# Selecting products shared with GpSimd, right halves kept by VectorE, and a router for four groups at once

**Profiler page.** One profiled execution on the slowest core, in us unless ns is written; L12 is line 12 of the kernel. 1 busy time (PEld: TensorE's weight loads), 2 busy tenths in 40 slices (PEclk: granted clock), 3 DMA queues, 4 the chain that ended last, 5 costly groups with the idle time before them and its releaser, 6 DMA issues.

```text
span 417.6 us, 8680 instructions
## 1 busy us (share of the span) xinstructions
PE 408.6 (98%) x2947; PEld 332.7 (80%) x2947; DVE 313.4 (75%) x733; ACT 248.9 (60%) x552; POOL 190.2 (46%) x194
## 2 busy tenths in 40 slices
PE   8999999999999999999999999999999999999996
PEld 5668788888899999999999998885665756657564
DVE  6997999997976766665666654859678786787855
ACT  3996566475356565556556554238467484674955
POOL 4410079701764454454445105637566575765110
PEclk9999999999999999999999999999999999999999
DMA  8999200000365655556565423312232232322102
GB/s 247 372 389 360 78 0 2 1 2 9 100 195 160 171 158 164 156 174 164 149 181 158 107 76 99 89 51 65 79 111 88 64 115 74 117 88 64 50 27 76
DMA packets 37290, 50.44 MB, mean 121 GB/s; under 512 B 4504, under 2 KB 30496, under 8 KB 37248
## 3 DMA queue, kind: packets, MB, share of 16 engines
q1 hardware_dynamic: 29904, 31.76, 22.6%
q0 software_dynamic: 6480, 17.70, 16.0%
q10 hardware_dynamic: 864, 0.43, 0.4%
HBM read 32.18 MB, written 17.69 MB: 119 GB/s over the span
## 4 chain that ended last, share of the span: by engine, by line
PE 83%; DVE 9%; ACT 5%; DMA 1%; issue 1%; ACTq 0%; DVEq 0%
PE bank L1181 17%; PE bank L1183 16%; PE bank L1182 16%; PE bank L1456 13%; PE bank L1471 6%; PE bank L1345 4%; PE bank L1384 2%; PE bank L1383 2%; PE bank L1365 2%; ACT xtr L482 2%; PE bank L1422 2%; ACT xtT L496 2%; DVE hsl L802 1%; DVE hsf L795 1%; DMA xres<-in_x 1%
## 5 line engine op out<-in xcount | busy, mean ns | idle before, releaser
L419 POOL DMA_INDIRECT xg<-kept,perm x71 | 68.5, 965 | 82.9 <-PE bank L1345 49.9
L1456 PE MATMUL bank<-h,wg 128*128 128x512 fp8e4 x256 | 61.9, 380 | 0.2 <-ACT ff L662 0.2
L426 POOL DMA_INDIRECT ga<-slots_out,slot x32 | 32.2, 1005 | 37.6 <-SPq L358 21.2
L1181 PE MATMUL bank<-w13h,xgl 128*128 x142 | 48.9, 344 | 0.1
L1003 DVE TENSOR_TENSOR hrl<-bank,hrh 128x256 fp32r<-128x256 f32 (+1 forms) x36 | 15.2, 421 | 44.2 <-ACT hrh L601 44.2
L1456 PEld LDWEIGHTS bank<-h,wg 128*128 128x128 fp8e4 x256 | 22.6, 98 | 31.5 <-ACT ff L662 12.5
L1183 PE MATMUL bank<-w13h,xgh 128*128 x142 | 45.5, 320 | 0.0
L1182 PE MATMUL bank<-w13l,xgh 128*128 x142 | 45.5, 320 | 0.0
L660 ACT ACTIVATE gel<-bank 128x512 bf16<-128x512 f32 x64 | 39.7, 620 | 6.7 <-PE bank L1456 3.5
L426 POOL DMA_INDIRECT gb<-slots_out,slot x32 | 37.9, 1184 | 9.8 <-issue 9.8
L408 POOL TENSOR_SCALAR places<-cst,placef 128x72 f16<-128x72 f32 x28 | 26.0, 948 | 33.0 <-DVE placef L890 33.0
(11 more groups left out here) (199 smaller groups left out, 1165.0 us busy)
## 6 DMA issues: line engine op xcount, KB each, us to landing
slots_out<-yr SPq DMA_DIRECT2D x35, 256.0 KB, 2.1
xres<-in_x SPq DMA_DIRECT2D x7, 512.0 KB, 8.9
kept<-xtr SPq DMA_DIRECT2D x7, 512.0 KB, 8.3
out_x<-fin SPq DMA_DIRECT2D x6, 512.0 KB, 2.8
w13raw<-in_rw SPq DMA_DIRECT2D x8, 352.0 KB, 5.8
w2raw<-in_rw SPq DMA_DIRECT2D x8, 256.0 KB, 6.5
wgst<-in_wgate SPq DMA_DIRECT2D x16, 128.0 KB
xg<-kept,perm POOLq DMA_INDIRECT x71
```

What stands on the lines that cost most here:

```text
L419: pool.indirect_dma_start(out=xg[i % GATHERS][:, j, :], out_offset=None, in_=kept, in_offset=bass.IndirectOffsetOnAxis(perm[:, 2 * i + j:2 ...
L426: pool.indirect_dma_start(out=buf[:, g % 2, j, :], out_offset=None, in_=slots_out, in_offset=bass.IndirectOffsetOnAxis(slot[:, k, g * GT + ...
L1181: pe.matmul(dst, al, bh, start=first, stop=False, skip_group_check=True)
L1456: ins = pe.matmul(bank[bk][:, :], wg8[:, kk, half, c * P:(c + 1) * P], h8[:, k, kk, :], start=(kk == 0), stop=(kk == KC - 1))
```

**Timings so far.**

| | before |
|---|---|
| time, median of 3 | 419.64 us |
| span of the profiled execution | 417.6 us |
| PE busy in the span | 408.6 us (98%) |
| DVE busy | 313.4 us (75%) |
| ACT busy | 248.9 us (60%) |
| POOL busy | 190.2 us (46%) |
| 9.00 to 28.70 us: PE, DVE, ACT, POOL busy | 18.25, 19.29, 18.40, 7.68 us of 19.70 |
| the same stretch: granted clock, DMA | 1.00, 379 GB/s |

**Computes.**

```python
def reference(x, itok_B_0_7, fside_8xS_0, itok_B_0_6, L0_cond_weights, ...):
    def _L0_cond_ref(x, subjects, weights, bias):      # x (128, 32, 256), weights (8, 32, 32)
        w = weights[subjects]
        b = bias[subjects]
        out = jnp.einsum('bct,bcd->bdt', x, w)
        return out + b[:, :, None]

    def _L0_ffn_ref(x, gate_w, w1, w2, w3, sw1, sw2, sw3):
        xt = x.reshape(-1, D)                          # 4096 tokens of 256
        scores = jax.nn.softmax((xt @ gate_w.T).astype(jnp.float32), axis=-1)
        top_w, top_idx = jax.lax.top_k(scores, 2)      # 8 experts
        dense_w = jnp.zeros((T, E), x.dtype).at[jnp.arange(T)[:, None], top_idx].add(top_w)
        for e in range(E):
            h = jax.nn.silu(xt @ w1[e].T) * (xt @ w3[e].T)
            y = y + dense_w[:, e:e + 1] * (h @ w2[e].T)
        z = jax.nn.silu(xt @ sw1.T) * (xt @ sw3.T) @ sw2.T
        return (y + z).reshape(B, S, D)
    ...
    x = x + _L0_ffn_ref(_L0_cond_ref(x, itok_B_0_7, L0_cond_weights, fside_8xS_0), ...)
    x = x + _L1_ffn_ref(_L1_cond_ref(x, ...), L1_ffn_w_gating, L1_ffn_w_linear)
    return x
```

**Patch.** GpSimd makes the multiplications of groups 2, 3, 5, 6 and 7 into a buffer of its own with two places, and VectorE only adds them up. VectorE copies the right half of the transposed rows of groups 1 to 6; ScalarE copies the left halves, and both of groups 0 and 7. The routers of groups 0 to 3 run together behind the transposes of group 5, those of groups 4 to 6 behind the transposes of group 6 and `logits(0)`. GpSimd's copies for `gate4` stand between its second and third product, its rounding of weights and rows behind its last. The dummy products `ones` of the start become 44 and 11 instead of 33 and 4.

```diff
@@ -51,6 +51,8 @@
 SPREAD = 2
 GATHERS = 3
 MASKED = -1e30
+POOL_ROWS = (2, 3, 5, 6, 7)
+SPLIT_KEEP = range(1, GROUPS - 1)
 
 
 C_ID, C_LOW, C_BLK, _, C_ADAPTER, _, C_DESC, C_EXCL, C_J = 0, 128, 256, 260, 261, 262, 264, 272, 336
@@ -175,6 +177,7 @@
         px = [pc[0]]
         xtL_last = at("xtL_last", [P, KC, GTOK], F32R, [px[0]])
         xtT_last = at("xtT_last", [P, KC, GTOK], F32, px)
+        prod_pool = at("prod_pool", [P, 2, GT, CH, E], F32, [px[0]])
         xsh = at("xsh", [P, 2, KC, GTOK], F32R, px)
         assert px[0] <= top_at, (px[0], top_at)
 
...
@@ -383,16 +386,24 @@
             pool.wait_ge(s("pick_in"), 16)
             pool.tensor_scalar(hot_out[:, :], pick[:, 0:BATCH], pick[:, BATCH + CH:BATCH + CH + 1].bitcast(F32),
                               pick[:, BATCH + CH + 1:].bitcast(F32), ALU.is_equal, ALU.mult).then_inc(s("out_ready"), 1)
-            pool.wait_ge(s("gate_in"), 32)
-            pool.wait_ge(s("gate_spread"), 1)
-            for m in range(HALF):
-                pool.tensor_copy(gate4[:, :, m, m * E:(m + 1) * E], gatew[:, :, :]).then_inc(s("gate_spread"), 1)
+            pool.wait_ge(s("table_in"), 16)
+            pool.wait_ge(s("hot_ready"), 2)
+            for n, g in enumerate(POOL_ROWS):
+                if n == 2:
+                    pool.wait_ge(s("gate_in"), 32)
+                    pool.wait_ge(s("gate_spread"), 1)
+                    for m in range(HALF):
+                        pool.tensor_copy(gate4[:, :, m, m * E:(m + 1) * E], gatew[:, :, :]).then_inc(s("gate_spread"), 1)
+                if n >= 2:
+                    pool.wait_ge(s("rows_ready"), POOL_ROWS[n - 2] + 1)
+                pool.tensor_tensor(prod_pool[:, (n + 1) % 2], *picks(g * GT, (g + 1) * GT), ALU.mult).then_inc(s("weighed"), 1)
 
             pool.wait_ge(s("sw_in"), 32)
             for k in range(KC):
                 pool.tensor_copy(sw13h[:, k, :], swst[:, k * 2 * SHARED:(k + 1) * 2 * SHARED]).then_inc(s("sw_hi"), 1)
             def shared_x_hi(i):
                 pool.wait_ge(s("xtT_ready"), i * 2 + 2)
+                pool.wait_ge(s("rows_ready"), POOL_ROWS[-1 - (i == 0)] + 1)
                 pool.tensor_copy(x_hi_of(i).rearrange("p a b -> p (a b)"), xT_of(i)[:, :, :].rearrange("p a b -> p (a b)")
                                  ).then_inc(s("xs_hi"), 1)
 
@@ -490,8 +501,8 @@
                 act.activation(x_hi_of(i).rearrange("p a b -> p (a b)"), xT_of(i)[:, :, :].rearrange("p a b -> p (a b)"),
                                ACT.Copy).then_inc(s("xs_hi"), 1)
 
-            def keep_xT(i):
-                for c in range(KC):
+            def keep_xT(i, parts=range(KC)):
+                for c in parts:
                     act.wait_ge(s("T_done"), i * KC + c + 1)
                     act.activation(xT_of(i)[:, c, :], bank[6 + c][:, :], ACT.Copy).then_inc(s("xtT_ready"), 1)
 
@@ -504,8 +515,8 @@
             conditioned(0)
             for g in range(1, GROUPS):
                 conditioned(g)
-                keep_xT(g - 1)
-                if g == HALF + 1:
+                keep_xT(g - 1, range(1) if g - 1 in SPLIT_KEEP else range(KC))
+                if g == HALF + 2:
                     keep_raw(0)
             def shared_silu(i, c, buffers=hidden_s):
                 sil, b, rows = buffers[0], c % 2, SCH[c][1]
@@ -738,6 +749,18 @@
                 selected[0] += 1
                 dve.wait_ge(s("rows_ready"), selected[0])
 
+            def add_pool_rows(g):
+                n = POOL_ROWS.index(g)
+                dve.wait_ge(s("weighed"), n + 1)
+                dve.tensor_reduce(wrow[:, g * GT:(g + 1) * GT, :].rearrange("p t j -> p (t j)"),
+                                  prod_pool[:, (n + 1) % 2].rearrange("p t j e -> p (t j) e"), AX.X, ALU.add
+                                  ).then_inc(s("rows_ready"), 1)
+                selected[0] += 1
+
+            def keep_right(i):
+                dve.wait_ge(s("T_done"), i * KC + 2)
+                dve.tensor_copy(xT_of(i)[:, 1, :], bank[7][:, :]).then_inc(s("xtT_ready"), 1)
+
             def shared_x_lo(i):
                 dve.wait_ge(s("xs_hi"), i + 1)
                 if i == EARLY:
@@ -747,11 +770,8 @@
                 dve.tensor_tensor(x_lo_of(i).rearrange("p a b -> p (a b)"), xT_of(i)[:, :, :].rearrange("p a b -> p (a b)"),
                                   x_hi_of(i).bitcast(F32).rearrange("p a b -> p (a b)"), ALU.subtract).then_inc(s("xs_split"), 1)
 
+            one_hot_rows(GT, TILES)
             dve.wait_ge(s("table_in"), 16)
-            dve.wait_ge(s("hot_ready"), 1)
-            weigh_rows(0, GT)
-            add_rows(0, GT)
-            one_hot_rows(GT, TILES)
             dve.wait_ge(s("hot_ready"), 2)
             def shared_weight_lo(k):
                 dve.wait_ge(s("sw_hi"), k + 1)
@@ -763,9 +783,17 @@
                                       sw2h[:, :, :].bitcast(F32).rearrange("p a b -> p (a b)"), ALU.subtract
                                       ).then_inc(s("sw_split"), 1)
 
-            for i in range(1, GROUPS):
-                weigh_rows(i * GT, (i + 1) * GT)
-                add_rows(i * GT, (i + 1) * GT)
+            for g in range(GROUPS):
+                if g in POOL_ROWS:
+                    add_pool_rows(g)
+                else:
+                    weigh_rows(g * GT, (g + 1) * GT)
+                    add_rows(g * GT, (g + 1) * GT)
+                if g - 2 in SPLIT_KEEP:
+                    keep_right(g - 2)
+            for i in SPLIT_KEEP:
+                if i > GROUPS - 3:
+                    keep_right(i)
             shared_weight_lo(0)
             shared_weight_lo(1)
             shared_x_lo(0)
@@ -1227,13 +1255,13 @@
                 for _ in range(n):
                     pe.matmul(bank[7][:, 0:P], onesb[:, :], onesb[:, :], start=True, stop=True)
 
-            ones(WARM + WARM // 2)
+            ones(2 * WARM)
             pe.wait_ge(s("out_ready"), 1)
             for j in range(GT):
                 ins = pe.matmul(bank[5][j * CH:(j + 1) * CH, 0:TILES], pick[:, BATCH:BATCH + CH].bitcast(F32),
                                 hot_out[:, j * TILES:(j + 1) * TILES], start=True, stop=True, tile_position=(0, j * CH))
             ins.then_inc(s("bias_made"), 1)
-            ones(4)
+            ones(WARM // 2)
             condition(0)
             ones(WARM // 2)
             for i in range(GROUPS - 1):
@@ -1241,12 +1269,10 @@
                 if i == 0:
                     pe.wait_ge(s("shapes_in"), 16)
                 transpose_xt(i)
-                if i == 1:
+                if i == HALF + 1:
                     pe.wait_ge(s("gate_spread"), 1 + HALF)
-                if i >= 1:
-                    router(i - 1)
-                if i == GROUPS - 2:
-                    logits(0)
+                    for g in range(HALF):
+                        router(g)
 
             def ranks():
 
@@ -1304,7 +1330,9 @@
                         if c == 2 and j % 2 == 1:
                             ins.then_inc(s("z_done"), 1)
 
-            router(GROUPS - 2)
+            logits(0)
+            for g in range(HALF, GROUPS - 1):
+                router(g)
             pe.wait_ge(s("sw_split"), KC)
             shared_up(0, True, parts=[0])
             transpose_xt(GROUPS - 1)
```

More of the change, by code:

```diff
@@ L267, in s @@
             return S[name]
-        for name in ("ids_in front_in pick_in table_in const_in shapes_in gate_in sw_in hot_ready rows_ready c_link c_prep out_ready bias_made bias_ready "
+        for name in ("ids_in front_in pick_in table_in const_in shapes_in gate_in sw_in hot_ready rows_ready weighed c_link c_prep out_ready bias_made bias_ready "
                      "cond_done xt_ready T_done xtT_ready gate_spread raw_done raw_kept logit_psum "
```

**Forecast.** ScalarE was taken to bound the kernel ahead of the first shared product, TensorE after it. The product starting 2.2 us later gave 419.64 + 2.2 = 421.8 us, with 8 chances in 10 for 419.9 to 423.4.

**Outcome.** Run time went up by 1.7%.

The changed kernel takes 426.63 us (median of 5, 425.62 to 428.61) beside 419.44 us for the kernel before on the same chip: ratio 1.0172, 95% interval 1.0154 to 1.0190. It is 7.2 us slower, where 2.2 was forecast. The profiled execution is one of the slower ones, 427.97 us; its span is 8.5 us longer than that of the kernel before (417.6 us).

What follows compares the result with a forecast made beforehand.

Steps and rivals of the forecast that it cites:

- gives five multiplications away: VectorE before the first shared product: loses five multiplications, gets six copies of 0.61 us each, which is no worse.
- the 2.2 that the forecast gave for the whole: Start of the first shared product: 30.9 instead of 28.7 us, 2.2 us later.
- The tail: After group 6's transposes: VectorE's copy 0.6, weight split 1.69, low part 1.22, in that order; 3.6 us before the product.
- The block of four routers: On TensorE between the transposes of groups 5 and 6, ahead of the last conditioning: 4 x 0.64 = 2.6 us.
- one of two causes: Two orders give the gain back: four routers in one block (2.6 us), and VectorE's work behind group 6's transposes (3.6 us).
- ScalarE's relief: Groups 1 to 6: right copy of 0.49 us off ScalarE, 2.9 us in all; copies every 2.0 us.
- the forecast had allowed 0.6: Before selecting group 4, VectorE waits for group 1's transposes: 0.6 us allowed; group 5's transposes end near 22.9 us.
- The delay is carried to the end: From the first shared product on: TensorE has all its work still to do and carries the 2.2 us to 421.8.

**Why the prediction was wrong.**

**The main cause was not in the sum.** When GpSimd and VectorE both had a multiplication of two tensors in SBUF to do, one waited for the other. The kernel before, first selection and first conditioning, and further down two selections beside GpSimd's casts:

```profile
3.44 1.24 DVE L732 TENSOR_TENSOR prod<-tabr,hot 128x1024 f32<-128x1024 f32 x1
...
6.56 1.17 PE L1194 MATMUL bank<-xres,wrow 32*32 32x256 f32 x32 [0.44 <-DMA xres<-in_x]
...
18.26 1.04 POOL L396 CAST xsh<-xtT 128x1024 fp32r<-128x1024 f32 x1
18.97 1.40 DVE L732 TENSOR_TENSOR prod<-tabr,hot 128x1024 f32<-128x1024 f32 x1
...
21.01 1.04 POOL L396 CAST xsh<-xtT 128x1024 fp32r<-128x1024 f32 x1
...
21.66 1.46 DVE L732 TENSOR_TENSOR prod<-tabr,hot 128x1024 f32<-128x1024 f32 x1
```

In the changed kernel GpSimd's first two products (4.24 to 8.87 us) kept VectorE's first multiplication waiting: it lasted 6.27 us instead of 1.24. That is the selection everything waits for, so the first conditioning moved from 6.56 to 11.26 us, 4.70 of the 6.53 us by which the first shared product starts later. With GpSimd's five products put into the kernel before, and the right halves, the routers and the dummy products left as they were, the first multiplication lasts 6.26 us and the kernel takes 424.50 us beside 420.06. With the changed kernel's GpSimd made to wait for the first two selections, the multiplication lasts 1.28 us and the time falls from 7.2 to 3.7 us over the kernel before (426.63 to 423.84 us). That is less than the 4.70, as GpSimd's products then come later and VectorE waits for them. With all products on VectorE it lasts 1.23 us while the loads run on, so it is not the data that came late. This is the step of the forecast that failed: it had said that VectorE "gives five multiplications away" and is no worse off; it took what stayed there at its old durations, and put GpSimd's products at nothing, as if they ran beside. The rest of the 6.53 us, 1.8, is near the 2.2 that the forecast gave for the whole. The kernel before held a hint: two of VectorE's eight multiplications lasted 1.40 and 1.46 us, beside GpSimd's casts, which read a single tensor.

The Trainium skill's page "SBUF — State Buffer", section "Who interferes with whom", says that a VectorE instruction with two SBUF inputs contends with a GpSimd instruction that reads SBUF, and that the one issued first keeps the shared ports for the whole instruction. The trace agrees on the blocking: 6.27 us, ending 1.08 us behind GpSimd's products. The Trainium skill's section also says that `tensor_reduce`, which has one input, never contends on this chip. The trace agrees: the addition at 24.60 took 1.21 us, with GpSimd's product running from 24.01. The recorded starts do not agree on the order: VectorE's multiplication is recorded from 3.68 and GpSimd's from 4.24, and VectorE waited, for two products.

**The tail was right.** The forecast gave 3.6 us (its three terms, 0.6, 1.69 and 1.22, add up to 3.5) from the end of group 6's transposes to the first shared product, as VectorE copies, splits the weights and takes the low part in that order. It measured 3.61 (0.69 for the copy), against 1.92 before. With the weights split ahead of the copy it measured 2.59, and the kernel takes 425.52 us, 5.5 over the kernel before instead of 7.2.

**The block of four routers was mis-sized.** It was put at 4 x 0.64 = 2.6 us; back to back the 64 matmuls take 1.95 us at full clock. With the routers back in their places the shared product starts 1.0 us earlier and the time is 427.27 us, 7.1 over the kernel before instead of 7.2. So the order of the routers, named as one of two causes, is worth at most 1.0 us in the traces and nothing that the times show.

**ScalarE's relief was real and useless.** Where rows are ready its copies follow each other in 1.9 to 2.0 us (17.58 to 19.48, 24.76 to 26.75), as forecast, instead of 2.45. But the selection for group 4, held back by the copy of group 1's right half ahead of it, for which VectorE waited 2.78 us, made ScalarE's steps 3.36 us apart there (19.48 to 22.84), 1.4 over the usual 2.0 where the forecast had allowed 0.6. All in all group 6's transposes end 20.4 us behind the first conditioning, where before it was 20.2. The forecast amounts to 20.7 (27.3 less the old 6.56), close by luck: group 5's transposes came 0.5 us later than it had them, and what stands behind them, the block of routers above all, took 0.8 us less.

**The delay is carried to the end, and grows.** That TensorE has no slack to make it up was right. What was left out is that TensorE, idle for 1.91 us ahead of the shared product, then runs at half its clock from about 36.6 to 40 us: 7.80 us from that product to the logits instead of 6.21. Two other kernels whose clock fell there, with all products on VectorE and with the routers back in their places, also took 7.80 us. The three whose clock stayed at 1.00 there, with dummy products in the gap, with GpSimd made to wait, and with the weights split first, took 6.17 to 6.21. That is 1.6 us, beside 0.3 us in one late step of VectorE. The sum for the profiled execution: 4.70 + 0.14 + 1.69 + 1.6 + 0.3 = 8.4 of 8.5 us. By medians it is 7.2; the five executions spread over 3 us, and only one has a trace. The granted clock over the whole span is 0.988 in the profiled one and 0.991 or 0.992 in the three fastest (425.62 to 426.63 us), so these spent less time at half clock.

The causes do not add up one by one. The products alone cost 4.4 us and the rest of the change without them 4.2, together 7.2. With the products alone VectorE is held by GpSimd's; in the one trace of the rest alone TensorE waits for VectorE's selections, six times and 7.0 us in all.

**What to carry to other kernels.**

Before work is moved from VectorE to GpSimd, look at what VectorE does meanwhile: if VectorE's instruction reads two tensors from SBUF and GpSimd's reads from it too, one waits for the other, and the gain is only what GpSimd does beside VectorE's other instructions. GpSimd's casts, with one input, are enough: beside one a multiplication of VectorE took 1.83 instead of 1.22 us, with all products on VectorE. Above all keep GpSimd off those inputs until the first result that everything waits for is out; one wait gave back 2.8 us here by the times, 3.5 by what each kernel is over the kernel before. An engine that gets a copy for relief also gets that copy's wait, in order: what does not need the wait belongs ahead of it.

**What the runs showed of the hardware.**

- Two multiplications of 128x1024, one on each engine, do not run side by side in these traces. On GpSimd one lasts 2.33 to 2.38 us undisturbed. Where they met while GpSimd ran two in a row, with GpSimd made to wait for the first selections, VectorE waited 0.96 us and GpSimd 0.99 us; in the first meeting of the changed kernel VectorE waited through both.
- Who comes first in that first meeting differs between executions with the same order of instructions: VectorE recorded at 3.76 and GpSimd at 4.23 us gave 1.23 us for VectorE and 6.28 for GpSimd's two; 3.68 and 4.24 gave 6.27 and 4.63. The two kernels profiled with VectorE first took 424.93 and 422.56 us in that execution and 2.4 to 5.1 us more in all their others. That is in line with it but does not show it: those have no trace, and with all products on VectorE one execution of five took 3 to 4 us more than the rest as well.
- TensorE's granted clock fell to 0.50 (1.2 GHz) in the last 2 of 4.46 us of idleness and stayed there until about 16 us; behind 1.91 us it fell again, from about 36.6 to 40 us. In the same place it also fell behind 1.93 us (all products on VectorE) and 1.58 us (routers back), and stayed at 1.00 behind 0.96 us (GpSimd made to wait) and 1.00 us (dummy products in the gap). The length of the wait alone does not decide: in the kernel with more dummy products the clock stayed at 1.00 behind 1.82 us of idleness at 18.1 us. The Trainium skill's page "TensorE: Matmul & The Clock Gate", section "What's actually happening", tells of two states, 1.2 and 2.4 GHz; the trace agrees: in slices of 1 us it gives 0.50 from 10 to 16 and from 37 to 40 us.
